# Moving the last two probability chunks and half of a rounding from VectorE to ScalarE, with new orders on all engines

**Profiler page.** One profiled execution on the slowest core, in us unless ns is written; L12 is line 12 of the kernel. 1 busy time (PEld: TensorE's weight loads), 2 busy tenths in 40 slices (PEclk: granted clock), 3 DMA queues, 4 the chain that ended last, 5 costly groups with the idle time before them and its releaser, 6 DMA issues.

```text
span 404.5 us, 7462 instructions
## 1 busy us (share of the span) xinstructions
PE 358.4 (89%) x2618; PEld 294.5 (73%) x2626; DVE 311.4 (77%) x925; ACT 197.6 (49%) x334; POOL 120.4 (30%) x93
## 2 busy tenths in 40 slices
PE   8999988898799999957486899996999889999995
PEld 7766867667587787736264787794878767898895
DVE  1898665679738989979989899999797999654543
ACT  2481643224523462444726476982474455764441
POOL 0302000026621874434584516445012320003000
PEclk9999998899969999989799799999799999999999
DMA  8800699999952993459900000000000000000000
GB/s 268 321 21 2 212 278 193 286 298 231 192 197 112 167 173 152 177 207 156 119 2 2 0 1 2 0 2 2 0 28 1 2 2 27 2 0 2 28 1 26
DMA packets 53618, 39.33 MB, mean 97 GB/s; under 512 B 36295, under 2 KB 46927, under 8 KB 53326
## 3 DMA queue, kind: packets, MB, share of 16 engines
q1 hardware_dynamic: 51940, 36.66, 38.0%
q10 hardware_dynamic: 1642, 2.21, 1.6%
HBM read 21.10 MB, written 17.73 MB: 96 GB/s over the span
## 4 chain that ended last, share of the span: by engine, by line
PE 52%; DVE 30%; DMA 4%; SPq 4%; issue 4%; ACT 2%; ACTq 2%; POOL 0%; DVEq 0%
PE ps L1340 9%; PE ps L1146 5%; PE ps L1213 5%; SPq L446 3%; DVE x L1014 3%; PE ps L1174 3%; PE ps L1323 2%; DVE sm L848 2%; PE ps L1324 2%; PE ps L1325 2%; DVE RF L918 2%; DVE hm L920 2%; DVE mx L843 2%; PE ps L1131 2%; PE ps L1175 2%
## 5 line engine op out<-in xcount | busy, mean ns | idle before, releaser
L1340 PEld LDWEIGHTS ps<-RE 128*128 128x128 f32 x512 | 61.1, 194 | 4.7 <-ACT RE L698 2.7
L1340 PE MATMUL ps<-RE 128*128 128x128 f32 x512 | 62.7, 277 | 1.8 <-DVE x L1014 1.3
L698 ACT ACTIVATE RE<-ps,RL 128x512 f32<-128x512 f32 x64 | 43.8, 688 | 29.1 <-PE ps L1325 28.5
L505 POOL TENSOR_TENSOR RS<-RS,mx 128x1232 f32<-128x1232 f32 x16 | 36.0, 2251 | 70.8 <-DVE mx L843 70.7
L509 POOL TENSOR_TENSOR RS<-RS,fac 128x1232 f32<-128x1232 f32 x16 | 36.4, 2277 | 48.3 <-DVE fac L853 48.3
L1014 DVE SCALAR_TENSOR_TENSOR x<-ps,RL,x 128x128 f32<-128x128 f32 x128 | 35.8, 342 | 17.3 <-PE ps L1340 17.0
L1213 PE MATMUL ps<-outV,RT 128*128 128x128 f32 (+1 forms) x320 | 43.0, 295 | 1.2 <-issue 0.7
L1213 PEld LDWEIGHTS ps<-outV,RT 128*128 128x128 f32 (+1 forms) x320 | 41.4, 209 | 2.9 <-issue 2.5
L1146 PE MATMUL ps<-hr,hqs 64*128 64x108 f32 x512 | 36.5, 293 | 3.5 <-DVE RZ L795 1.7
L1146 PEld LDWEIGHTS ps<-hr,hqs 64*128 64x128 f32 x512 | 33.3, 202 | 6.6 <-ACT hqs L588 2.3
L806 DVE TENSOR_TENSOR RS<-ps,RS 128x512 f32<-128x512 f32 (+1 forms) x48 | 27.5, 583 | 13.7 <-PE ps L1177 5.9
(11 more groups left out here) (164 smaller groups left out, 746.1 us busy)
## 6 DMA issues: line engine op xcount, KB each, us to landing
pos_scratch<-RZ SPq DMA_DIRECT2D x32, 432.0 KB, 5.2
RS<-pos_scratch SPq DMA_DIRECT2D x64, 154.0 KB, 5.5
vo_scratch<-RS SPq DMA_DIRECT2D x4, 616.0 KB
outV<-vo_scratch SPq DMA_DIRECT2D x4, 576.0 KB, 5.4
RE<-in_ew SPq DMA_DIRECT2D x2, 1024.0 KB, 5.8
x<-in_x SPq DMA_DIRECT2D x4, 256.0 KB, 10.1
out<-x SPq DMA_DIRECT2D x4, 256.0 KB, 2.2
outV<-in_wffn SPq DMA_DIRECT2D x1, 768.0 KB, 13.0
```

The source lines that it names most:

```text
L505: nc.gpsimd.tensor_tensor(s_heads(t), s_heads(t), wide(mx, t), ALU.subtract).then_inc(sm_sub, 1)
L698: nc.scalar.activation(ehT[:, j % EHR, :], ps[:, e1_bank(g, k), :], ACT.Silu, bias=eb1[:, k:k + 1]).then_inc(eh_done, 1)
L1340: last = nc.tensor.matmul(ps[:, e2_bank(g, e), D * k:D * k + D], ehT[:, (2 * j + i) % EHR, P * k:P * k + P], ew2[:, 2 * e + i, :], start=( ...
```

**Starting point.**

| engine | busy us | share of the span | instructions |
|---|---|---|---|
| TensorE, matmul (PE) | 358.4 | 89% | 2618 |
| TensorE, weight load (PEld) | 294.5 | 73% | 2626 |
| VectorE (DVE) | 311.4 | 77% | 925 |
| ScalarE (ACT) | 197.6 | 49% | 334 |
| GpSimd (POOL) | 120.4 | 30% | 93 |

**Task.**

```python
# attention, per batch
attn = softmax(scores / sqrt(128), axis=2)           # scores: content, position and bias terms
out = einsum("bijn,bjdn->bidn", attn, hv) * hw[:, :, None, :]
out = layernorm(out.reshape(Bq, Lq, D_V * N_HEADS) @ Wo + residual)
...
# feed-forward
def act_quant(x):
    scale = 127.0 / clip(max(abs(x), axis=-1, keepdims=True), 1e-05)
    return clip(round(x * scale), -128.0, 127.0) / scale
gate = silu(act_quant(x) @ weight_quant(w_gate).T)
up = act_quant(x) @ weight_quant(w_up).T
return act_quant(gate * up) @ weight_quant(w_down).T
```

**Patch.** Step pu moves from VectorE to ScalarE: the two copies of the last probability chunks, with the same waits. The second half of step fh, the subtraction of the large constant with the result in bfloat16, moves from VectorE to ScalarE behind the first half; it has become an activation with a negative bias, and waits on ScalarE's own first half. The order lists of all five engines are new: step pu stands in ScalarE's list and in VectorE's no more, and steps of every stage have changed places, the products of values and output weights (v) and the maxima (mx) among them.

```diff
@@ ORDERS (all five engines have a new order; of it only these lines of ScalarE, VectorE and TensorE) @@
...
-r3.1.2 r3.1.3 ex8 pt7 c10 fq0 ex9 fg0 c11 sp0 fg1 sp1 pt8 fh0 fg2 fh1 pt9 ft0 fg3 fh2 ex10 ft1 ft2 fh3 c12 ft3 ex11 c13 gn0 gh0 pt10 ex12 c14 rn0 ex13
+h3.1.1 c8 r3.1.0 c9 r3.1.1 pt6 r3.1.2 r3.1.3 c10 pu6 ex8 pt7 ex9 pu7 fq0 fg0 c11 sp0 pt8 pu8 fg1 fh0 fg2 fh1 pt9 ft0 fg3 ex10 ft1 pu9 fh2 fh3 c12 ft2
-pu7 fg0 nm9 pv7 fg1 pu8 fh0 mx10 fg2 fh1 mx11 pv8 fg3 fh2 fd0 nm10 fh3 fd1 c12 fd2 mx12 fd3 pu9 gs0 c13 ya1 gn0 nm11 pv9 yn1 mx13 go0 pu10 rs0 fs1 c14
+nm5 r3.0.2 ya0 nm6 pv4 r3.0.3 h3.1.0 nm7 yn0 h3.1.1 pv5 c8 mx8 c9 r3.1.0 r3.1.1 mx9 r3.1.2 r3.1.3 fs0 c10 fq0 pv6 nm8 c11 fg0 pv7 nm9 fg1 pv8 mx10 fg2
+mx11 fg3 nm10 fd0 c12 fd1 mx12 fd2 fd3 gs0 c13 gn0 ya1 pv9 yn1 mx13 go0 rs0 fs1 rn0 c14 pv10 fq1 nm11 c15 rl0 rw0 nm12 fg4 pv11 fg5 nm13 rb0 fg6 n0.0
-pu4 r3.0.1 pt5 r3.0.2 pv4 r3.0.3 pu5 h3.1.0 pt6 h3.1.1 pv5 c8 pu6 r3.1.0 c9 r3.1.1 r3.1.2 r3.1.3 pt7 pv6 c10 fq0 fg0 c11 pu7 pv7 fg1 pt8 pu8 fg2 pt9
+r3.0.2 pu4 r3.0.3 pv4 h3.1.0 pt5 pu5 h3.1.1 pv5 c8 r3.1.0 c9 r3.1.1 pt6 r3.1.2 r3.1.3 c10 pu6 pt7 pu7 pv6 fq0 fg0 c11 pv7 pt8 fg1 pu8 pv8 fg2 ft0 pt9
...
@@ -287,7 +286,7 @@
         in_pos = [sem(f"in_pos{g}") for g in range(GROUPS)]
         c_done, c_evac, hw_done = sem("c_done"), sem("c_evac"), sem("hw_done")
         sm_max, sm_sub, sm_exp, sm_fac, sm_norm = (sem(f"sm_{n}") for n in ("max", "sub", "exp", "fac", "norm"))
-        pt_done, pt_act, pt_dve, qres_done = sem("pt_done"), sem("pt_act"), sem("pt_dve"), sem("qres_done")
+        pt_done, pt_act, pt_last, qres_done = sem("pt_done"), sem("pt_act"), sem("pt_last"), sem("qres_done")
         xb_done, x1_done = sem("xb_done"), sem("x1_done")
 
         full6, out6, full7, out7 = sem("full6"), sem("out6"), sem("full7"), sem("out7")
@@ -617,6 +616,15 @@
                     act.wait_ge(nm_done, t // GT + 1)
                     nc.scalar.activation(qres[:, t % 2, :], x[:, t, :], ACT.Identity, bias=nmr[:, t:t + 1], scale=rstd0[:, t:t + 1]).then_inc(qres_done, 1)
 
+                def pu_step(t):
+
+                    if t >= 2:
+                        act.wait_ge(full7, use7["pv", t - 2] + 1)
+                    bank = bank4(4 + turn[("pu", t), 2] % 2)
+                    act.wait_ge(pt_done, 3 * t + 3)
+                    nc.scalar.copy(pT[:, t % 2, KCH - 2, :], bank[:, 0, :])
+                    nc.scalar.copy(pT[0:KROWS[-1], t % 2, KCH - 1, :], bank[0:KROWS[-1], 1, :]).then_inc(pt_last, 1)
+
                 def fq_step(g):
                     k = use6["fq", g]
                     act.wait_ge(full6, k + 1)
@@ -633,6 +641,10 @@
                 def fh_step(t):
                     act.wait_ge(hs_done, t + 1)
                     nc.scalar.activation(hid[:, t % 2, :], hid[:, t % 2, :], ACT.Copy, bias=MAGIC, scale=hinv[:, t:t + 1]).then_inc(hq1_done, 1)
+                    if t >= 2:
+                        act.wait_ge(full6, use6["ft", t - 2] + 1)
+                    act.wait_ge(hq1_done, t + 1)
+                    nc.scalar.activation(hq[:, t % 2, :], hid[:, t % 2, :], ACT.Copy, bias=-MAGIC).then_inc(hq_done, 1)
 
                 def ft_step(t):
                     act.wait_ge(full6, use6["ft", t] + 1)
@@ -697,7 +709,7 @@
                         act.wait_ge(sp_done, 2)
                     nc.scalar.activation(ehT[:, j % EHR, :], ps[:, e1_bank(g, k), :], ACT.Silu, bias=eb1[:, k:k + 1]).then_inc(eh_done, 1)
 
-                do = {"pre": pre, "j": j_step, "ws": ws_step, "kw": kw_step, "q": q_step, "v": v_step, "h": h_step, "r": r_step, "c": c_step, "ex": ex_step, "pt": pt_step, "fq": fq_step, "fg": fg_step,
+                do = {"pre": pre, "j": j_step, "ws": ws_step, "kw": kw_step, "q": q_step, "v": v_step, "h": h_step, "r": r_step, "c": c_step, "ex": ex_step, "pt": pt_step, "pu": pu_step, "fq": fq_step, "fg": fg_step,
                       "fh": fh_step, "ft": ft_step, "sp": sp_step, "gn": gn_step, "gh": gh_step, "rn": rn_step, "rh": rh_step, "rl": rl_step, "rw": rw_step, "m": m_step}
                 for kind, n in schedule("act"):
                     if kind in do:
@@ -851,15 +863,6 @@
                         dve.wait_ge(sm_norm, t - SR + 1)
 
                     nc.vector.scalar_tensor_tensor(fac[:, r, :], hw[:, t, :], 1.0, sm[:, r, :], ALU.add, ALU.mult).then_inc(sm_fac, 1)
-
-                def pu_step(t):
-
-                    if t >= 2:
-                        dve.wait_ge(full7, use7["pv", t - 2] + 1)
-                    bank = bank4(4 + turn[("pu", t), 2] % 2)
-                    dve.wait_ge(pt_done, 3 * t + 3)
-                    nc.vector.tensor_copy(pT[:, t % 2, KCH - 2, :], bank[:, 0, :])
-                    nc.vector.tensor_copy(pT[0:KROWS[-1], t % 2, KCH - 1, :], bank[0:KROWS[-1], 1, :]).then_inc(pt_dve, 1)
 
                 def pv_step(t):
                     k = use7["pv", t]
@@ -923,13 +926,6 @@
                     nc.vector.tensor_scalar(hinv[:, one], hinv[:, one], 127.0, None, ALU.mult).then_inc(hs_done, 1)
                     nc.vector.tensor_scalar(hdq[:, one], hm[:, one], wmean[:, 2:3], 1.0 / 127.0, ALU.mult, ALU.mult)
 
-                def fh_step(t):
-
-                    dve.wait_ge(hq1_done, t + 1)
-                    if t >= 2:
-                        dve.wait_ge(full6, use6["ft", t - 2] + 1)
-                    nc.vector.tensor_scalar(hq[:, t % 2, :], hid[:, t % 2, :], MAGIC, None, ALU.subtract).then_inc(hq_done, 1)
-
                 def fd_step(t):
                     dve.wait_ge(full7, use7["fd", t] + 1)
                     nc.vector.scalar_tensor_tensor(x[:, t, :], ps[:, 7, 0:D], hdq[:, t:t + 1], x[:, t, :], ALU.mult, ALU.add).then_inc(out7, 1)
@@ -1016,8 +1012,8 @@
                     last.then_inc(acc_done, 1)
 
                 do = {"j": j_step, "qs": qs_step, "qn": qn_step, "q": q_step, "wa": wa_step, "kw": kw_step, "v": v_step, "h": h_step, "r": r_step, "c": c_step,
-                      "ub": ub_step, "qw": qw_step, "mx": mx_step, "nm": nm_step, "pu": pu_step, "pv": pv_step, "ya": ya_step,
-                      "yn": yn_step, "fs": fs_step, "fq": fq_step, "fg": fg_step, "fh": fh_step, "fd": fd_step, "gs": gs_step, "gn": gn_step, "go": go_step,
+                      "ub": ub_step, "qw": qw_step, "mx": mx_step, "nm": nm_step, "pv": pv_step, "ya": ya_step,
+                      "yn": yn_step, "fs": fs_step, "fq": fq_step, "fg": fg_step, "fd": fd_step, "gs": gs_step, "gn": gn_step, "go": go_step,
                       "rs": rs_step, "rn": rn_step, "rl": rl_step, "rw": rw_step, "rb": rb_step, "n": n_step}
                 for kind, n in schedule("dve"):
                     if kind in do:
@@ -1156,7 +1152,7 @@
                         elif i < 2:
                             pe.wait_ge(pt_act, 2 * t + i + 1)
                         else:
-                            pe.wait_ge(pt_dve, t + 1)
+                            pe.wait_ge(pt_last, t + 1)
 
                 def c_step(t):
                     if t == 0:
@@ -1330,7 +1326,7 @@
                     pe.wait_ge(eh_done, g * ECH + 2 * e + 2)
                     if (g, e) == (GX, 0):
                         pe.wait_ge(pt_act, 2 * T)
-                        pe.wait_ge(pt_dve, T)
+                        pe.wait_ge(pt_last, T)
                     if g < GX and j:
                         pe.wait_ge(acc_done, j)
                     if (g, e) > (GX, 1):
```

**Estimate beforehand.** VectorE was taken to bound the middle and TensorE the last 75 us. Of 18.7 us moved, roughly 14 relieve the middle and about 8 count as gain: from 409.4 to 401.5 us, range 394 to 409.5.

**Effect.** Run time went down by 3.2%.

The change takes 394.38 us, the median of four runs (391.17 to 396.27), against 408.12 us for four runs of the kernel before. The ratio is 0.968, with a 95% interval of 0.957 to 0.978: 3.2% faster.

What follows compares the result with a forecast made beforehand.

Steps and rivals of the forecast that it cites:

- VectorE bounds the middle and TensorE the end: Whole run: VectorE busy 27.0 of 30 us in the middle, TensorE 69.3 of the last 75 us, each setting the pace there.
- The amounts moved: Per tile, two copies and a rounding leave VectorE: 18.7 us over 16 tiles, about 18 us on ScalarE.
- step from relief to gain: Middle, 150 to 330 us: of roughly 14 us VectorE relief, a bit over half, about 8 us, counted as gain.
- within 2%: Whole kernel: the outcome that the time changes by no more than 2%, chance 0.48.
- The way to the slower side: ScalarE's queue delivers probability chunks late; TensorE waits some 1 us more per tile, about 417 us; slower by over 2%: 0.07.

**Why the prediction held its range and missed the size.**

**The main cause.** The gain needs both halves at once. With the new orders alone the kernel took 409.3 us, with the two moves alone 411.4, with both 394.4, against 407 to 408 before. With the moves and the new orders only from 165 us on it took 391.9 us: the moves together with the new order of the feed-forward and expert stages are the cause, and the new start of the run adds nothing. In the old orders VectorE's relief was real (busy 23.0 us of the 30 from 180 to 210, 27.0 before) but TensorE got no more work through (20.6 us, 19.9 before). The stretch from 210 to 300 us tells the runs apart. Its rows give the length, then busy us and number of instructions of TensorE's matmuls and weight loads, VectorE, ScalarE and GpSimd, and the granted clock. First the three kernels that did not gain: before, the moves alone, the new orders alone:

```profile
210.00:300.00 90.00, 78.55 (x537) 66.43 (x540) 82.32 (x285) 55.43 (x86) 33.89 (x28) 0.92 0.00 1
210.00:300.00 90.00, 78.94 (x540) 66.32 (x539) 78.56 (x269) 59.84 (x102) 33.83 (x28) 0.92 0.01 4
210.00:300.00 90.00, 75.21 (x534) 61.19 (x533) 81.77 (x284) 55.05 (x86) 36.96 (x29) 1.00 0.00 1
```

and then the two that did, the change and the moves with the new orders from 165 us on:

```profile
210.00:300.00 90.00, 82.55 (x603) 68.40 (x604) 79.89 (x292) 64.41 (x112) 37.98 (x31) 1.00 0.01 4
210.00:300.00 90.00, 82.41 (x601) 68.20 (x602) 79.86 (x291) 64.37 (x111) 37.99 (x31) 1.00 0.01 4
```

With both halves TensorE runs 601 to 603 matmuls in these 90 us and is busy for 82.4 us or more; with either half alone it runs no more than before (534 to 540) and is busy for 78.9 us or less.

**That VectorE bounds the middle and TensorE the end: right for the place, not for the reason.** The gap to the kernel before is 1.6 us at the last position block (164 us), 5.6 us at the first feed-forward update (194 us), 15.1 us at the last attention output (296 us) and still 15.1 us at the last expert product. Nothing came from the first 120 us, and nothing from the last 75, as the prediction said. But VectorE's load did not bound the middle by itself: with the two moves alone it fell there, and the time did not.

**The amounts moved: right.** VectorE lost 18.1 us (18.7 forecast), and the same work costs 18.6 us on ScalarE (about 18 forecast; a 128-column copy took 265 ns, 240 were estimated). Of the 18.7 us, 14 were placed between 150 and 330 us, as about half of the copies and nearly all roundings. The sum holds, 14.2 us, but its parts do not: the copies of 11 of 16 tiles (6.15 us) and 12 of 16 roundings (8.07 us) start there in the kernel before.

**The sum: wrong in its step from relief to gain.** The prediction took 14 us of relief in the middle and credited a bit over half of it, 8 us, to the move, and it gave the new orders no term of their own. It forecast 401.5 us; 394.4 came. The runs show that there is no such fixed share. In the old orders the share is none: the moves alone were 1.4% slower. In the new orders it is most of it: with the rounding alone put back the time rose by 10.6 us for its 9.8 us of VectorE, with the copies alone put back by 7.6 us for 8.9, and with both by 14.5 us for 18.7. The term that was missing is the order of the late stages, worth 19.5 us once the work is moved (411.4 to 391.9), while all the new orders without the moves gained nothing (409.3). A half of the relief was a guess between these two. The time lies 0.4 us inside the range of 394 to 409.5 us, at its lower end, which is luck more than a proof of that share; "within 2%" had the larger chance, and 3.2% came.

**The way to the slower side: a real mechanism, met in another kernel and at another copy.** The prediction named ScalarE's one queue, which would deliver too late. With the moves in the old orders that happened: TensorE stood 4.33 us for a copy that waited in ScalarE's queue behind two rounding halves, a table load of 1.28 us and an exponential of 1.23 us. It was the copy of the rounded hidden values, with 5.6 us of waits in three from 165 to 300 us. The probability chunks that the prediction named came late too, but for less: 2.5 us in two waits for the second moved copy. The prediction gave this way 7.6 us more than before (417 against 409.4 us); that kernel was 1.4% slower, or some 6 us. In the change the new list puts the copy of the rounded values ahead of the next tile's rounding, and the waits for it sum to 1.0 us from 165 to 300 us (in the run with the old start) instead of 5.6; those for the moved probability copy hardly change (2.2 us).

The Trainium skill, page "Perfetto Trace Analysis", section "Optimizing Scalar/DVE Operations", says that handing work to ScalarE may make sense when VectorE is saturated. The runs agree for the new orders (394.4 us) and not for the old ones (411.4 us).

**The clock alone is not the cause, but may hold a part.** TensorE's mean granted clock, as a share of full speed, rose from 0.954 to 0.984 in the profiled runs, but the new orders alone had 0.978 and still a span of 404.4 us. Among executions of one kernel the time goes with the clock: the kernel before took 408.43 us at 0.954 and 403.06 us at 0.970, the kernel after 395.20 us at 0.967 and 391.17 us at 0.984. At 0.967 to 0.970 the two are still 7.9 us apart. So, as an estimate from these executions, up to about 6 of the 13.7 us between the medians came with the higher clock. Whether it is a cause there, or only goes along with the shorter waits of TensorE, no run shows.

**What stays open.** The lists of TensorE, ScalarE and VectorE lean on each other, so the new late orders were tried as a whole; which of their changes is worth how much was not measured. The one wait of 4.33 us is gone in the faster kernel, but near the same place that kernel has waits of 2.2 and 2.3 us for other results, so it explains little of the 19.5 us by itself.

**What to carry to other kernels.**

In this kernel, work taken from a full engine paid only as far as the in-order lists of the other engines let the next step come earlier. After a move, look at what now stands in front of the short, urgent instruction in the receiving engine's list, and at what TensorE could do meanwhile; then judge the move. Try the move and the new order apart and together before crediting either.

**What was not expected.**

Some of VectorE's tensor_scalar instructions from SBUF to SBUF stand still while a GpSimd instruction runs, and end with it or some 0.3 us behind it. From the timelines of the kernel before, VectorE's first (start, us), then GpSimd's, then TensorE's:

```profile
169.35 3.53 DVE L905 TENSOR_SCALAR dq<-am,wmean 128x4 f32<-128x4 f32 x2
...
189.28 1.88 DVE L931 TENSOR_SCALAR RF<-RF 128x512 bf16<-128x512 f32 x1
...
194.30 0.15 DVE L923 TENSOR_SCALAR hinv<-hinv 128x1 f32<-128x1 f32 x1
```

```profile
169.36 1.29 POOL L514 TENSOR_TENSOR x<-x,bbc 128x512 f32<-128x512 f32 x1 [5.94 <-ACT qres L618]
170.61 2.25 POOL L505 TENSOR_TENSOR RS<-RS,mx 128x1232 f32<-128x1232 f32 x1
...
188.51 2.36 POOL L520 TENSOR_TENSOR ew_lo<-RE,ew_hi 128x1024 fp32r<-128x1024 f32 x1
192.58 2.25 POOL L505 TENSOR_TENSOR RS<-RS,mx 128x1232 f32<-128x1232 f32 x1 [1.70 <-DVE mx L843]
```

```profile
174.77 0.37 PE L1174 MATMUL ps<-keyh,qTh 128*128 128x224 f32 x1 [3.40 <-DVE RS L806]
```

Two instructions of four columns took 3.53 us where the same pair took 0.36 us in the next group, ended at 172.88 with GpSimd's second instruction (172.86), and TensorE waited 3.40 us behind them. The rounding at 189.28 took 1.88 us (0.42 is its median) and ended at 191.16, after GpSimd's end at 190.87. Not every tensor_scalar is held: that of one column at 194.30 took its usual 0.15 us in the middle of a GpSimd instruction. In the kernel after, GpSimd's addition L514 has moved elsewhere and the scalings take their usual time:

```profile
L908 DVE TENSOR_SCALAR dq<-am,wmean x8: 222/228/231, 171.0 to 313.9; 128x4 f32<-128x4 f32 x8
```

The Trainium skill, page "SBUF — State Buffer", section "Who interferes with whom", says that VectorE in a 2-port mode, which tensor_scalar can enter, and GpSimd share a pair of ports that one instruction holds to its end. The trace agrees: 3.53 us against 0.36.

How much this gives is estimated from two runs with the same 877 VectorE instructions: the moves in the old orders have it busy for 298.3 us, the moves with the new late orders for 292.9. So about 5.4 of the 19.5 us between them can be VectorE standing still less, if its other instructions take the same time; it was not tried alone. It is not enough by itself: the new orders alone brought VectorE's same 925 instructions from 311.4 to 308.7 us, and the kernel gained nothing.
